# Attention with score banks handed round in pairs: one maximum and one exponential per pair of heads, weights eleven steps behind

## What was changed

Two tiles of 128x512 in neighbouring banks are one pair, and the six banks are a ring of three pairs. One VectorE instruction takes the maxima of a pair (128x2x512 in, 128x2 out) and one ScalarE instruction its exponentials. In a step TensorE issues first the two query tiles, then the two key tiles; a pair's first matmul waits until the pair three uses earlier has been read. The lag goes from 10 to 11, so the products with the values come after odd steps. A table places the small work: shift, turn, queries, keys, back and out in even steps, values in an odd one; back and out of a sequence come later, but not at the end.

```diff
--- before.py
+++ after.py
@@ -727,27 +727,24 @@
     misc, pv = s.bank(7), s.bank(6)
     rows = lambda r: slice(32 * r, 32 * r + 32)
 
-    QUADS, LAG = B * KV, 10
+    QUADS, LAG = B * KV, 11
     MAXIMA = 8 * QUADS
-    STEPS = 8 * (QUADS - 1) + LAG + 14
-
-    def misc_use(i):
-        m = i % 8
-        if m == 0 and 0 <= i - 8 < MAXIMA:
-            return "shift", (i - 8) // 8
-        if m == 2 and i < MAXIMA and (i - 2) // 8 % KV == 0:
-            return "values", (i - 2) // 32
-        if m == 3 and 0 <= i - LAG - 9 < MAXIMA:
-            return "turn", (i - LAG - 9) // 8
-        if m == 4 and i + 4 < MAXIMA and (i + 4) // 8 % 2 == 0:
-            return "keys", (i + 4) // 16
-        if m == 5 and 0 <= i - LAG - 11 < MAXIMA and (i - LAG - 11) // 8 % KV == KV - 1:
-            return "back", (i - LAG - 11) // 32
-        if m == 6 and i + 2 < MAXIMA:
-            return "queries", (i + 2) // 8
-        if m == 7 and 0 <= i - LAG - 13 < MAXIMA and (i - LAG - 13) // 8 % KV == KV - 1:
-            return "out", (i - LAG - 13) // 32
-        return None
+    STEPS = 8 * (QUADS - 1) + 25
+    placed = {}
+    for Q in range(QUADS):
+        placed[8 * Q + 8] = "shift", Q
+        placed[8 * Q + 20] = "turn", Q
+        if Q:
+            placed[8 * Q - 2] = "queries", Q
+        if Q % 2 == 0 and Q:
+            placed[8 * Q - 6] = "keys", Q // 2
+        if Q % KV == 0:
+            placed[8 * Q + 5] = "values", Q // KV
+        if Q % KV == KV - 1:
+            placed[8 * Q + (26 if Q < QUADS - 1 else 22)] = "back", Q // KV
+            placed[8 * Q + (42 if Q < QUADS - 1 else 24)] = "out", Q // KV
+    assert len(placed) == 2 * QUADS + QUADS - 1 + 2 * B - 1 + 3 * B
+    misc_use = placed.get
 
     use = {}
     for name in [("keys", 0), ("queries", 0)] + [misc_use(i) for i in range(STEPS)]:
@@ -758,19 +755,19 @@
 
         order = []
         for i in range(STEPS):
-            for k in range(2):
-                if i < MAXIMA:
-                    order.append(("max", 2 * i + k))
-                if 0 <= i - LAG < MAXIMA:
-                    order.append(("exp", 2 * (i - LAG) + k))
+            if i < MAXIMA:
+                order.append(("max", i))
+            if 0 <= i - LAG < MAXIMA:
+                order.append(("exp", i - LAG))
         return order
 
     order = score_uses()
-    RING = 6
+    RING = 3
     slot = {name: n for n, name in enumerate(order)}
-    bank_of = lambda which, n: s.bank(slot[which, n] % RING)
+    bank_of = lambda which, n: s.bank(2 * (slot[which, n // 2] % RING) + n % 2)
+    pair_of_banks = lambda which, i: s.psum[:, 2 * (slot[which, i] % RING):2 * (slot[which, i] % RING) + 2, :]
     max_head = lambda n: n // 2 % 2 * 2 + n % 2
-    exp_head = lambda n: (1 - n // 2 % 2) * 2 + n % 2
+    exp_head = max_head
     start_counters(nc, counters)
     block = ctx.enter_context(nc.Block())
 
@@ -796,9 +793,9 @@
         pe.wait_ge(zeroed, ONE + 3)
 
         def bank_free(which, n):
-            if slot[which, n] >= RING:
-                user, m = order[slot[which, n] - RING]
-                pe.wait_ge(maxed if user == "max" else exped, ONE + m + 1)
+            if n % 2 == 0 and slot[which, n // 2] >= RING:
+                user, m = order[slot[which, n // 2] - RING]
+                pe.wait_ge(maxed if user == "max" else exped, ONE + 2 * m + 2)
 
         def query_scores(n):
             Q, r, qt = n // 16, max_head(n), n % 16 // 4
@@ -862,9 +859,10 @@
             for k in range(2):
                 if i < MAXIMA:
                     query_scores(2 * i + k)
+            for k in range(2):
                 if 0 <= i - LAG < MAXIMA:
                     key_scores(2 * (i - LAG) + k)
-            if i % 2 == 0 and 0 <= i - LAG - 2 < MAXIMA:
+            if (i - LAG) % 2 == 0 and 0 <= i - LAG - 2 < MAXIMA:
                 weighed_values((i - LAG - 2) // 2)
             if misc_use(i):
                 misc_work(*misc_use(i))
@@ -892,11 +890,11 @@
             act.wait_ge(q_kept, ONE + Q + 1)
             act.sem_inc(misc_read, 1)
 
-        def weights(n):
-            Q, r, kt = n // 16, exp_head(n), n % 16 // 4
-            act.wait_ge(keyed, ONE + n + 1)
+        def weights(i):
+            Q, r, kt = i // 8, exp_head(2 * i), i % 8 // 2
+            act.wait_ge(keyed, ONE + 2 * i + 2)
             act.wait_ge(pv_ready, ONE + max(0, 4 * Q + kt - 1))
-            act.activation(E[:, kt % 2, r, :], bank_of("exp", n), ACT.Exp).then_inc(exped, 1)
+            act.activation(E[:, kt % 2, r:r + 2, :], pair_of_banks("exp", i), ACT.Exp).then_inc(exped, 2)
 
         def keep_raw(Q):
             act.wait_ge(pv_ready, ONE + 4 * Q + 4)
@@ -914,8 +912,7 @@
         keep_queries(0)
         for i in range(STEPS):
             if 0 <= i - LAG < MAXIMA:
-                for k in range(2):
-                    weights(2 * (i - LAG) + k)
+                weights(i - LAG)
             if i % 8 == (LAG + 8) % 8 and 0 <= i - LAG - 8 < MAXIMA:
                 keep_raw((i - LAG - 8) // 8)
             if misc_use(i):
@@ -938,13 +935,13 @@
         s.dequantise(dve)
         dve.wait_ge(zeroed, ONE + 3)
 
-        def maxima(n):
-            Q, r, qt = n // 16, max_head(n), n % 16 // 4
-            if n % 16 == 0 and Q > 1:
+        def maxima(i):
+            Q, r, qt = i // 8, max_head(2 * i), i % 8 // 2
+            if i % 8 == 0 and Q > 1:
                 dve.wait_ge(misc_ready, ONE + use["shift", Q - 2] + 1)
-            dve.wait_ge(scored, ONE + n + 1)
-            dve.tensor_reduce(mrow[:, Q % 2, qt, 32 * r + MAX_ROW:32 * r + MAX_ROW + 1], bank_of("max", n), AX.X,
-                              ALU.max).then_inc(maxed, 1)
+            dve.wait_ge(scored, ONE + 2 * i + 2)
+            dve.tensor_reduce(mrow[:, Q % 2, qt, :].rearrange("p (r c) -> p r c", c=32)[:, r:r + 2, MAX_ROW],
+                              pair_of_banks("max", i), AX.X, ALU.max).then_inc(maxed, 2)
 
         def shift(Q):
             dve.wait_ge(misc_ready, ONE + use["shift", Q] + 1)
@@ -983,8 +980,7 @@
 
         for i in range(STEPS):
             if i < MAXIMA:
-                for k in range(2):
-                    maxima(2 * i + k)
+                maxima(i)
             if misc_use(i):
                 name, n = misc_use(i)
                 if name == "shift":
```

## The computation

```python
def _L0_attn_a_ref(x, Wq, Wk, Wv, Wo):      # x is the layer norm of the residual
    q = (x @ Wq).reshape(b, s, H, HD).transpose(0, 2, 1, 3)
    k = (x @ Wk).reshape(b, s, KV, HD).transpose(0, 2, 1, 3)
    v = (x @ Wv).reshape(b, s, KV, HD).transpose(0, 2, 1, 3)
    k = jnp.repeat(k, GROUPS, axis=1)
    v = jnp.repeat(v, GROUPS, axis=1)
    attn = jnp.einsum('bhqd,bhkd->bhqk', q, k) * scale
    attn = attn + slopes[None, :, None, None] * rel[None, None, :, :]
    attn = jax.nn.softmax(attn, axis=-1)
    out = jnp.einsum('bhqk,bhkd->bhqd', attn, v)
    return out.transpose(0, 2, 1, 3).reshape(b, s, H * HD) @ Wo
```

## Baseline

| what | value |
|---|---|
| median of 3 runs | 2576.5 us (2569.22 to 2579.95) |
| the profiled execution's own time | 2576.87 us |
| its span | 2575.2 us |
| busy over the span | PE 2043.6 us (79%), DVE 1451.1 us (56%), ACT 980.8 us (38%) |
| 100 to 200 us (attention) | PE 100.00, DVE 62.99, ACT 55.34 of 100 us; granted clock 1.00 |
| 400 to 500 us (attention) | PE 100.00, DVE 64.53, ACT 56.47 of 100 us; granted clock 1.00 |
| maxima, L946 | 512 of 686 ns, idle before them 178.5 us, of it 172.7 us ended by PE L809 |
| exponentials, L899 | 512 of 597 ns, idle before them 181.8 us, ended by PE L817 |

### One profiled run, no edit

The page is one execution under the profiler, slowest core; times in us unless marked ns, Lnnn a source line. Parts: engine busy times, 40 slices in busy tenths (PEclk is TensorE's granted clock), DMA queues, the critical chain, the costliest instruction groups (busy, mean ns, idle before and its releaser), DMA issues. The chain is left out here.

```text
span 2575.2 us, 63327 instructions
## 1 busy us (share of the span) xinstructions
PE 2043.6 (79%) x26632; PEld 1199.8 (47%) x26632; DVE 1451.1 (56%) x2528; ACT 980.8 (38%) x1642; POOL 687.4 (27%) x619
## 2 busy tenths in 40 slices
PE   6999999998548457888888888888877185388986
PEld 2333333332437324666666666666665174133332
DVE  4666666664414127766767777767652242156765
ACT  3555555555213143322332333332212032165654
POOL 1000000000141506444544554454410513211101
PEclk8999999999669677899999999988986598598998
DMA  4000000000112100000000000000001121000000
GB/s 158 1 1 1 1 1 1 1 1 5 68 51 57 46 3 10 20 20 20 18 21 19 11 19 21 23 13 19 20 20 66 41 57 49 17 0 5 4 9 17
DMA packets 44245, 60.16 MB, mean 23 GB/s; under 512 B 11088, under 2 KB 37840, under 8 KB 43472
## 3 DMA queue, kind: packets, MB, share of 16 engines
q1 hardware_dynamic: 36720, 38.52, 5.0%
q0 software_dynamic: 7264, 17.84, 2.3%
HBM read 25.90 MB, written 15.73 MB: 16 GB/s over the span
## 5 line engine op out<-in xcount | busy, mean ns | idle before, releaser
L946 DVE TENSOR_REDUCE work<-psum 128x1 f32<-128x512 f32 x512 | 329.0, 686 | 178.5 <-PE psum L809 172.7
L809 PE MATMUL psum<-work 32*128 32x512 f32 x1024 | 358.4, 643 | 0.8 <-ACT work L890 0.8
L817 PE MATMUL psum<-work 32*128 32x512 f32 x1024 | 355.0, 631 | 0.0
L899 ACT ACTIVATE work<-psum 128x512 f32<-128x512 f32 x512 | 277.8, 597 | 181.8 <-PE psum L817 181.8
L1471 POOL TENSOR_TENSOR work<-work,w 128x512 f32<-128x512 f32 x128 | 139.8, 1092 | 237.3 <-DVE work L1551 231.7
L809 PEld LDWEIGHTS psum<-work 32*128 32x128 f32 x1024 | 114.8, 186 | 169.4 <-DVE work L946 105.9
L1371 ACT ACTIVATE work<-psum 128x512 f32<-128x512 f32 x128 | 76.5, 597 | 296.0 <-PE psum L1132 296.0
L1132 PE MATMUL psum<-xn,w 128*128 128x256 f32 x512 | 160.7, 442 | 23.9 <-DVE work L1555 16.1
L1481 POOL TENSOR_TENSOR work<-work 64x512 f32<-64x512 f32 x128 | 162.5, 1269 | 36.8 <-PE psum L1149 29.1
L789 POOL TENSOR_TENSOR work<-work 128x512 f32<-128x512 f32 x16 | 20.2, 1265 | 533.9 <-ACT work L882 533.9
L827 PE MATMUL psum<-work 128*32 128x512 f32 x1024 | 136.4, 605 | 4.1 <-ACT work L899 4.1
(11 more groups left out here) (291 smaller groups left out, 3996.5 us busy)
## 6 DMA issues: line engine op xcount, KB each, us to landing
sq<-work SPq DMA_DIRECT2D x448, 32.0 KB, 1.9
work<-expert_w SPq DMA_DIRECT2D x2, 4120.0 KB, 12.8
work<-moe_in SPq DMA_DIRECT2D x48, 128.0 KB, 2.3
moe_out<-work POOLq DMA_DIRECT2D x48, 128.0 KB, 2.5
w<-weights SPq DMA_DIRECT2D x1, 3421.0 KB, 12.7
moe_in<-sq POOLq DMA_DIRECT2D x6, 512.0 KB, 11.5
x<-x_in SPq DMA_DIRECT2D x1, 2048.0 KB, 7.8
out<-x SPq DMA_DIRECT2D x8, 256.0 KB, 2.0
```

Of the source, the lines that this page charges most:

```text
L809: pe.matmul(bank_of("max", n), qop[rows(r), Q % 3, qt * P:(qt + 1) * P], kop[rows(r), Q // 4 % 2, Q // 2 % 2, :], start=True, stop=True, t ...
L817: pe.matmul(bank_of("exp", n), kop[rows(r), Q // 4 % 2, Q // 2 % 2, kt * P:(kt + 1) * P], qop[rows(r), Q % 3, :], start=True, stop=True, t ...
L899: act.activation(E[:, kt % 2, r, :], bank_of("exp", n), ACT.Exp).then_inc(exped, 1)
L946: dve.tensor_reduce(mrow[:, Q % 2, qt, 32 * r + MAX_ROW:32 * r + MAX_ROW + 1], bank_of("max", n), AX.X, ALU.max).then_inc(maxed, 1)
```

## Expected

Bound by a loop of TensorE, one maximum and TensorE again. Per quad 2.15 us lost against about 2.2 gained, over 32 quads about -1.5 us, plus 1 to 2 us of lag: 2575 us, range 2556 to 2596.

## Timing with the edit

The edit cost 1.0% of the run time.

| | before | after |
|---|---|---|
| median | 2576.53 us (4 runs, 2569.22 to 2579.95) | 2602.26 us (4 runs, 2598.1 to 2607.54) |
| ratio after / before | | 1.0104 (95% interval 1.0075 to 1.0132) |
| profiled execution, its span | 2576.87, 2575.2 us | 2601.04, 2599.4 us |
| attention: first score matmul | 39.61 us | 40.08 us |
| first quad's raw output kept | 75.22 us | 82.76 us |

The kernel became 1.0% slower. VectorE and ScalarE are busy for less time than before (1433.0 and 958.7 us), and nothing was gained by it.

The account below looks back on a forecast made before the run.

Parts of the forecast that it names:

- this loop: Attention: TensorE, one maximum and TensorE again bound the kernel; two steps and their product take 3.96 us.
- the hole: TensorE's wait for maxima between two score steps, 1.4 us; shift, queries and keys placed there stop being exposed.
- the size of the loop: Two score steps and product: grows by 0.54 us to about 4.5 us, four times a quad, 2.15 us more.
- The instruction's price: VectorE maxima of a pair: an instruction on 1024 columns takes 1224 ns against 686 ns on 512.
- the two effects: Per quad, longer loop 2.15 us lost, covered small work about 2.2 us gained; over 32 quads about -1.5 us.
- the start, a term that the forecast put at nothing: Time until the first raw output: the prediction gave no cost there.
- one more step of lag: End of attention: the longer lag adds 1 to 2 us.
- The way to slower that the prediction named: Late second query pair holds up next step's key pair, 0.1 us per two steps, 2589 us; slower 0.22.

## Afterwards

### Why it was slower: the pair is the unit of the wait

**The main cause.** TensorE's period of two score steps and one product is closed by a wait for a score bank, and that wait grew. Before, the last tiles of the second step needed one maximum and one exponential of the first step, each of a single 128x512 tile: they started 1.91 us after the first. In a ring of pairs the second step's key pair needs the maxima of both query tiles and no exponential: it starts 2.55 us after the first. The period went from 3.96 to 4.60 us, four to a quad, 32 quads; that alone is 2.6 us a quad. With the ring of pairs alone (lag and small work as before) the kernel took 2666.55 us, ratio 1.0314 (1.0256 to 1.0372). With the new lag and places alone (single tiles) it took 2538.58 us, ratio 0.9815 (0.9757 to 0.9872). The change is both at once, 1.0104 (1.0075 to 1.0132), and the traces give the parts in us a quad:

| | old places, lag 10 | new places, lag 11 |
|---|---|---|
| single tiles | 18.28 | 16.54 |
| pairs | 20.91 | 18.78 |

The pairs cost 2.2 to 2.6, the places give back 1.7 to 2.1, and 0.50 a quad is left, 14.4 us over 29 quads. Together with 9.5 us at the start and the end of the layer that is the 24 us by which the two traces differ. Lag and places changed together in every run, so neither has a price of its own.

**It is the wait for the maxima.** Its weight is shown by turning the order round: with the key pair first in every step, the last pair waits for the exponentials (1.02 us) and not for the maxima (1.23 us); it starts 2.33 us after the first, a quad falls from 18.78 to 17.78 us, and the kernel to 2574.92 us, ratio 0.9962 (0.9936 to 0.9987), with the same instructions on every engine.

One thing was not taken apart: the ring of pairs also changed the order within a step, from alternating tiles to both query tiles and then both key tiles. A ring of six single tiles in that new order was not run. By the ring's arithmetic its last key tile would still wait for the second maximum, so the order may cost as much as the pairing.

**It is hardly the merged instruction.** With two maxima and two exponentials per pair, but TensorE still waiting for whole pairs, a quad takes 18.63 us. Two single maxima take 1.29 us back to back, the merged one 1.23; so merging saves 0.06 us of VectorE, and loses 0.11 us by starting only after the second tile's signal (1.27 us after the pair's first matmul and not 1.16).

**What the prediction had right.** It named this loop, saw that the pair ring lengthens it and that the new places hide shift, queries and keys in the hole, and said that the two nearly cancel. They nearly do: 2.2 to 2.6 against 1.7 to 2.1.

**The steps that failed.** First, the size of the loop. The forecast was 2.45 us to the last pair and 4.5 us a period: it added 0.54 us for the wider instruction to the 1.91 us of single tiles. The instruction's price was read off another VectorE operation on 1024 columns (1224 ns) and fits (1226 ns). But the sum kept the 1.16 us at which a single tile's maximum starts, and a merged instruction starts after the second tile's signal, at 1.27 us: 2.55 us to the last pair and 4.60 us a period. The forecast for the two effects was 2.15 us a quad lost and 2.2 gained, about -1.5 us over 29 quads, and +14.4 us were measured. Of these 15.9 us, 0.11 us in each of the 116 periods is 12.8. Most of the rest is that the periods with keys, back or out take 4.70 us and not 4.60.

The Trainium skill, page "TensorE: Matmul & The Clock Gate", section "The cost: per-tile semaphore tail", says that the completion increments of packed matmuls are written one after the other, about 26 ns each. The order of events here agrees with it, the size doesn't: VectorE's reader that waits for the second tile starts 110 ns after the one that waits for the first. In the two kernels with single tiles, ScalarE's reader of the tile issued second starts only 0.04 us after VectorE's reader of the first (1.20 and 1.16 us). The measurement decides the size, and what makes up the 0.11 us stays open.

Second, the start, a term that the forecast put at nothing: it had 1 to 2 us for one more step of lag, at the end. Measured are 2.0 us at the end of the layer and 7.5 us until the first raw output. From the first score matmul to the first key matmul pass 15.6 us before and 22.3 us after. TensorE runs at its lower level, granted 0.50, until near 49 us before the change and until near 63 us after it (49 and 64 us in a second trace of each). After the change that is the whole stretch up to the first key scores. Of the 6.7 us, 2.0 are a block of keys that the new table moved ahead of the first key scores, and 1.0 is the one step more of lag (two query steps take 2.0 us there). The other 3.7 us are the same work taking longer: the second quad's queries, for example, took 1.05 us at the upper level and take 2.0 us at the lower. The same page, section "What's actually happening", names these two levels and says that activity releases the upper one, and the trace agrees with the levels. Why the rise comes later stays open: TensorE is busy for all of the 5 us from 45 us on in both kernels, and the rise came late with the new places alone (near 64 us) and with the pairs alone (near 69 us) alike.

**The way to slower that the prediction named** was not the one. It feared that queries and keys push the second query pair so late that its maxima hold up the next step's key pair, some 0.1 us more a period and 2589 us in all. Behind queries that pair starts 2.1 us after the first, as feared, but the same step's key pair starts at 2.56 us, as in the other periods, and the period is 4.61 us. The next step's key pair does come 0.07 us behind its query pair, and that period, the one with the shift, takes 4.63 us: once a quad, 0.03 us. Behind keys, every other quad, the same step's key pair is late (2.64 us) and the period 0.1 us longer; that is not the next step's pair, and comes to 1.6 us in all.

**Why the matmul can't start before the reader is done.** The Trainium skill, page "PSUM — Partial Sum Buffer", section "PSUM bank collisions raise a hardware error", says that two engines may not access the same bank in the same partition at the same time. No run here shows that. A matmul would also write over scores not yet read, so it has to wait for the last reader of its tile in any case. What can be chosen is which reader, how much it reads, and how long ago it began.

### What to carry to other kernels

When buffers go round a ring, write down for the last matmul of a period which earlier reader it waits for, and count from the start of that reader's input: merging two reads into one saves instructions on an engine that wasn't the limit and makes the engine that refills the buffer wait for both. With the same merged reads, giving that last wait the faster reader recovered 1.0 us of 18.8 a quad. Look apart at what a change does besides: moving small work into an existing wait was worth 1.7 us a quad on its own, and the two belonged in separate changes.

### What the runs showed of the hardware that was not expected

VectorE's reader of a pair starts 1.27 us after the pair's first matmul, a reader of its first tile alone 1.16 us after, though both tiles run side by side on different row groups.

The granted clock's rise at the start of the first layer came near 49 us in the kernel before, near 63 us in the kernel after and near 69 us with the pairs alone. It moved by up to 20 us with the order of the instructions, and stayed within 1 us between two traces of one kernel.
